# Attention outputs transposed in blocks, projections inside the attention loop, and six filler products per batch

**Profile.** The page is one execution under the profiler, slowest core; times in us unless marked ns, Lnnn a source line. Parts: engine busy times, 40 slices in busy tenths (PEclk is TensorE's granted clock), DMA queues, the critical chain, the costliest instruction groups (busy, mean ns, idle before and its releaser), DMA issues.

```text
span 570.1 us, 16164 instructions
## 1 busy us (share of the span) xinstructions
PE 486.7 (85%) x6242; PEld 329.4 (58%) x6242; DVE 366.6 (64%) x795; ACT 283.9 (50%) x530; POOL 269.1 (47%) x303
## 2 busy tenths in 40 slices
PE   8975699677978889859961799999999999999877
PEld 7863356335656656747851356666666666665455
DVE  3879672067688687736878576666666666666145
ACT  4556455224655565650340066655556666665153
POOL 9300260007567675660060388888866666563100
PEclk9997699899799898987955799999999999999989
DMA  8900145737477673230030265555555555553394
GB/s 240 248 1 1 51 163 181 140 77 165 117 153 166 151 168 94 73 85 1 0 138 30 74 200 204 193 205 199 200 207 191 200 196 198 189 189 126 110 282 115
DMA packets 44357, 81.53 MB, mean 143 GB/s; under 512 B 6129, under 2 KB 30593, under 8 KB 44289
## 3 DMA queue, kind: packets, MB, share of 16 engines
q0 software_dynamic: 14288, 52.31, 29.0%
q1 hardware_dynamic: 28880, 25.52, 17.2%
q10 hardware_dynamic: 1120, 2.71, 1.6%
HBM read 65.13 MB, written 14.93 MB: 140 GB/s over the span
## 4 chain that ended last, share of the span: by engine, by line
PE 62%; DVE 18%; DMA 9%; issue 5%; ACT 4%; POOL 1%; SPq 1%; POOLq 0%; ACTq 0%; DVEq 0%
PE ps L1561 19%; PE ps L1581 10%; PE ps L1447 7%; PE ps L1337 4%; DVE attended L1040 3%; PE ps L1571 3%; PE ps L1491 3%; DVE mx L1013 3%; DMA qk_scratch<-weights 2%; PE ps L1625 2%; PE ps L1283 2%; PE ps L1553 2%; PE ps L1351 2%; DMA arena<-y_scratch 1%; PE ps L1370 1%
## 5 line engine op out<-in xcount | busy, mean ns | idle before, releaser
L1561 PE MATMUL ps<-weights,shared_c 128*128 x516 | 125.2, 379 | 0.8 <-ACT shared_c L806 0.8
L755 ACT ACTIVATE arena<-ps,shift 128x512 f32<-128x512 f32 x64 | 40.3, 680 | 67.3 <-PE ps L1351 67.3
L1561 PEld LDWEIGHTS ps<-weights,shared_c 128*128 128x128 f16 x516 | 47.0, 98 | 41.7 <-issue 1.1
L811 ACT COPY arena<-ps 128x1024 f16<-128x1024 f16 x43 | 43.5, 1012 | 50.7 <-PE ps L1571 50.7
L1581 PE MATMUL ps<-weights,arena 128*128 x516 | 64.8, 274 | 2.4 <-ACT arena L811 2.4
L1013 DVE TENSOR_REDUCE mx<-ps 128x8 f32<-128x1024 f32 x32 | 38.4, 1201 | 38.1 <-PE ps L1351 37.9
L606 POOL DMA_INDIRECT y_scratch<-shared_c,dst_i x43 | 43.0, 1000 | 40.8 <-DVE shared_c L1190 35.7
L1581 PEld LDWEIGHTS ps<-weights,arena 128*128 128x128 f16 x516 | 45.9, 97 | 26.0 <-issue 19.3
L579 POOL DMA_INDIRECT shared_c<-x_scratch,src_i x43 | 40.8, 949 | 37.0 <-DVE tab L1173 24.5
L572 POOL TENSOR_TENSOR weights<-stage,weights 128x512 f16<-128x512 f32 x24 | 27.9, 1161 | 58.9 <-ACT weights L748 58.7
L591 POOL DMA_INDIRECT arena<-in_b,tab x43 | 47.1, 1096 | 13.1 <-issue 13.1
(11 more groups left out here) (226 smaller groups left out, 1028.7 us busy)
## 6 DMA issues: line engine op xcount, KB each, us to landing
stage<-in_L_ffn_W POOLq DMA_DIRECT2D x24, 256.0 KB, 3.5
weights<-in_L_ffn_W POOLq DMA_DIRECT2D x24, 256.0 KB, 4.1
arena<-qk_scratch SPq DMA_DIRECT2D x32, 141.0 KB, 4.1
weights<-in_patches SPq DMA_DIRECT2D x8, 384.0 KB, 10.6
x_scratch<-shared_c SPq DMA_DIRECT2D x3, 768.0 KB, 3.7
qk_scratch<-weights ACTq DMA_DIRECT2D x4, 564.0 KB
qk_scratch<-weights SPq DMA_DIRECT2D x4, 564.0 KB
arena<-qk_scratch SPq DMA_DIRECT2D x32, 70.5 KB, 4.3
```

Source lines behind the costliest of these rows:

```text
L755: nc.scalar.activation(pe_all[:, HALF * r + q:HALF * (r + 1):2, 0:P], bank(2 + r).rearrange("p (j k) -> p j k", j=HQ), ACT.Exp, bias=shift ...
L811: nc.scalar.copy(sT[:, t.z, :, :, :].rearrange("p s m n -> p (s m n)"), bank(2).bitcast(fp16)).then_inc(a_sT, 1)
L1561: last = mm(o, xt[:, z, x, k, :], wres[:, s, bass.ds(e, 1), c:c + HID].rearrange("p e n -> p (e n)"), start=(k + x + s == 0), stop=(k == K ...
```

**Old kernel.**

| what | before |
|---|---|
| time, median of 3 | 576.06 us (575.7 to 579.1) |
| the profiled execution's own time | 571.95 us |
| its span | 570.1 us |
| TensorE busy, granted clock over the span | 486.7 us (85%), 0.925 |
| VectorE busy | 366.6 us (64%) |
| ScalarE busy | 283.9 us (50%) |
| GpSimd busy | 269.1 us (47%) |

**Reference program.**

```python
def reference(x, txt, ...):                      # x (16,3,128,128), txt (16,77,256)
    h = tokens_of_patches(x)                     # 16 batches x 64 tokens x 256
    h = concatenate([h, txt], axis=1)            # 141 tokens a batch, 2256 in all
    h = h + attn(layernorm(h))
    h = h + ffn(layernorm(h))                    # 8 experts, top 2, then Wf
    return h

def attn(x):                                     # 16 heads of 16
    q, k, v = heads(x @ wq + bq), heads(x @ wk + bk), heads(x @ wv + bv)
    att = where(causal, einsum('bhqd,bhkd->bhqk', q, k) / 4, -inf)
    y = einsum('bhqk,bhkd->bhqd', softmax(att), v)
    return y.transpose(0, 2, 1, 3).reshape(b, t, 256) @ wp + bp
```

**Change tried.**

- Tiles are laid out so that each image tile holds the 64 image tokens of two batches, and each text tile 128 consecutive rows of the flattened text. `segments` gives the pieces of a tile by batch.
- The values of each head get a 17th column of ones (`PW = HD + 1`), so one product gives outputs and softmax sum; the products with `dsel` are gone. Even and odd heads go to different columns of PSUM.
- VectorE transposes the outputs in 32 x 32 blocks out of PSUM (`take_outputs`), inverts the sums (one per query and head), multiplies, and transposes in blocks again into `aT`.
- Thirteen of 18 tiles are projected inside the loop over batches, each once its last batch has been normalised, with the residual sum and its statistics on VectorE. The other five come after the loop, and the norms of all tiles after these.
- Six filler products of 256 columns into columns of PSUM that hold nothing at that time stand in front of each batch's max-row product, from the third batch's on (`fill_wait(6)`).
- One multiply in the maxima is written as scalar_tensor_tensor; copies of values and of the transposed input take one instruction in place of two for an image tile.
- The order of some loads, the store of a text tile in pieces, and the order of the experts' weights follow the layout.

```diff
+    def segments(i):
+
+        if i < NI:
+            return [(2 * i + x, 0, IMG, IMG * x) for x in range(2)]
+        found, at = [], P * (i - NI)
+        end = min(at + P, B * TXT)
+        while at < end:
+            n = min(TXT - at % TXT, end - at)
+            found.append((at // TXT, IMG + at % TXT, n, at - P * (i - NI)))
+            at += n
+        return found
...
+    READY = sorted(range(NT), key=lambda i: (last_batch(i), i))
...
-        PW = 3 * HD
-        VW = H // 2 * PW
-        LATE = 4
+        PW = HD + 1
+        VW = H * PW
+        OW = 2 * HD
+        LATE = 5
...
-        Vm_flat = sb("Vm", [P, LATE * VW])
+        Vm_flat = sb("Vm", [P, LATE * VW + HD])
         Vr_flat = sb("Vr", [P, 2 * VW])
-        Vl = sb("Vl", [P, NV, H // 2, PW])
-        v_groups = [t.rearrange("p (b h w) -> p b h w", h=H // 2, w=PW) for t in (weights[:, 0:(B - LATE) * VW], Vm_flat[:, :], Vr_flat[:, :])]
...
-        attended = sb("attended", [P, 2 * D])
-        rd = attended[:, 0:2 * T].rearrange("p (r q) -> p r q", r=2)
+        QB = (T + 31) // 32
+        attended = sb("attended", [P, 2 * 2 * QB * OW])
+        by_query = attended[:, :].rearrange("p (r q b w) -> p r q b w", r=2, q=2, w=OW)
+        xn_flat = xn[:, :, :].rearrange("p z d -> p (z d)")
+        shares = xn_flat[:, 0:2 * QB * OW].rearrange("p (r b w) -> p r b w", r=2, w=OW)
+        rd = xn_flat[:, 2 * QB * OW:2 * QB * OW + 4 * QB].rearrange("p (r q b) -> p r q b", r=2, q=2)
...
+        taken = []
+        for b in range(B):
+            n = len(taken) - taken.count(None)
+            taken.append(n if n < NT and b - 2 >= last_batch(READY[n]) else None)
+        EARLY = len(taken) - taken.count(None)
...
-        def accumulated(r, j):
-
-            return ps[32 * j:32 * j + 32, 512 * (6 + r):512 * (7 + r)]
+        def accumulated(r, q, j):
+
+            o = 512 * (6 + r) + 32 * QB * q
+            return ps[32 * j:32 * j + 32, o:o + T]
...
-                for k in range(KD):
-                    last = nc.scalar.copy(flat_tile(xnT[:, 0, :, :], i)[:, k], tile_flat(bank(2 + n % 2, D), i)[:, k])
+                for part in range(parts_of(i)):
+                    last = nc.scalar.copy(flat_tile(xnT[:, 0, :, :], i, part), tile_flat(bank(2 + n % 2, D), i, part))
                 last.then_inc(a_xT, 1)
...
-                for q in range(2):
-                    last = nc.scalar.copy(dst[:, :, 2 * HD * q:2 * HD * q + HD],
-                                          bank(6 + n % 2, D)[0:m, :].rearrange("p (h w) -> p h w", w=2 * HD)[:, :, HD * q:HD * (q + 1)])
-                last.then_inc(a_v, 1)
+                nc.scalar.copy(dst[:, :, 0:HD], bank(6 + n % 2, D)[0:m, :].rearrange("p (h w) -> p h w", w=HD)).then_inc(a_v, 1)
...
-                link(V.tensor_tensor(mx[:, 1, :].rearrange("p (a j) -> p a j", j=4), mxl[:, :].unsqueeze(2).to_broadcast([P, 4, 4]),
-                                     jmask[:, :].unsqueeze(1).to_broadcast([P, 4, 4]), ALU.mult))
+                link(V.scalar_tensor_tensor(out=mx[:, 1, :].rearrange("p (a j) -> p a j", j=4), in0=mxl[:, :].unsqueeze(2).to_broadcast([P, 4, 4]),
+                                            scalar=1.0, in1=jmask[:, :].unsqueeze(1).to_broadcast([P, 4, 4]), op0=ALU.mult, op1=ALU.mult))
...
-            def invert_sums(b):
+            def take_outputs(b):
                 dve.wait_ge(p_pv, b + 1)
-                V.reciprocal(rd, both[:, :, T:2 * T]).then_inc(d_rc, 1)
+                V.transpose(attended[:, :].rearrange("p (r n) -> p r n", r=2), both[:, :, 0:2 * QB * 32]).then_inc(d_tk, 1)
 
             def normalise(b):
-                dve.wait_ge(d_rc, b + 1)
-                V.tensor_tensor(tile_order(aT, b, 0), both[:, :, 0:T - LAST].rearrange("p r (a c) -> p r a c", c=8),
-                                rd[:, :, 0:T - LAST].rearrange("p r (a c) -> p r a c", c=8), ALU.mult)
-                V.tensor_tensor(tile_order(aT, b, 1), both[:, :, T - LAST:T], rd[:, :, T - LAST:T], ALU.mult).then_inc(d_at, 1)
+                dve.wait_ge(d_tk, b + 1)
+                link(V.reciprocal(rd, by_query[:, :, :, :, HD]))
+                for r in range(2):
+                    last = V.tensor_tensor(shares[:, r].rearrange("p b (q d) -> p q b d", q=2), by_query[:, r, :, :, 0:HD],
+                                           rd[:, r].unsqueeze(3).to_broadcast([P, 2, QB, HD]), ALU.mult)
+                link(last)
+                V.transpose(aT[:, :, IMG * b:IMG * (b + 1)], shares[:, :, 0:2])
+                o = B * IMG + TXT * b
+                V.transpose(aT[:, :, o:o + 32 * (QB - 2)], shares[:, :, 2:QB]).then_inc(d_at, 1)
 
             dve.wait_ge(c_const, 1)
+            dve.wait_ge(c_hb, 1)
+
+            def add_residual(n):
+                i, m = READY[n], tile_rows(READY[n])
+                dve.wait_ge(p_pj, n + 1)
+                V.tensor_tensor(h[0:m, i, :], bank(5 if n < EARLY else (0, 1, 6, 7)[n % 4], D)[0:m, :], h[0:m, i, :], ALU.add).then_inc(d_r, 1)
+
+            def residual_stats(n):
+                dve.wait_ge(d_r, n + 1)
+                V.bn_stats(st[:, READY[n], 0, :], h[:, READY[n], :]).then_inc(d_pr, 1)
+
             for part in range(3):
                 maxima(0, part)
             keep_maxrows(0)
@@ -1057,35 +1107,33 @@
                 if b + 1 < B:
                     keep_maxrows(b + 1)
                 if b:
-                    invert_sums(b - 1)
+                    take_outputs(b - 1)
+                if taken[b] is not None:
+                    add_residual(taken[b])
                 if b + 2 < B:
                     maxima(b + 2, 1)
                 if b:
                     normalise(b - 1)
+                if taken[b] is not None:
+                    residual_stats(taken[b])
                 if b + 2 < B:
                     maxima(b + 2, 2)
-            invert_sums(B - 1)
+            take_outputs(B - 1)
             normalise(B - 1)
 
 
-            dve.wait_ge(c_hb, 1)
-            def residual_stats(i):
-                dve.wait_ge(d_r, i + 1)
-                V.bn_stats(st[:, i, 0, :], h[:, i, :]).then_inc(d_pr, 1)
-
+            for n in range(EARLY, NT):
+                add_residual(n)
+                if n > EARLY:
+                    residual_stats(n - 1)
+            residual_stats(NT - 1)
...
+            def fill_wait(n):
+
+                for _ in range(n):
+                    mm(bank(5, D), onesb[:, :], identb[:, :].unsqueeze(1).to_broadcast([P, 2, P]), start=True, stop=True)
+
             def weigh(b, q):
 
                 z = b % NV
                 if q == 0:
                     if b:
-                        pe.wait_ge(d_at, b)
+                        pe.wait_ge(d_tk, b)
                     pe.wait_ge(s_v[z], 16 * (b // NV + 1))
                 pe.wait_ge(a_ex, 5 * b + (3, 5)[q])
 
-                def product(r, c, n, values, weights):
+                for r in range(2):
                     for j in range(HQ):
                         hd = HALF * r + 2 * j + q
-                        last = mm(accumulated(r, j)[:, c:c + n], values(hd), weights[:, hd, 0:n],
-                                  start=(q == 0 and c == 0), stop=(q == 1 and c == T + P), tile_position=(0, 32 * j))
-                    return last
-
+                        mm(accumulated(r, q, j), value_cols(b, hd), pe_all[:, hd, :], start=(q == 0), stop=False, tile_position=(0, 32 * j))
                 for r in range(2):
-                    product(r, 0, T, lambda hd: values_of(b)[:, hd // 2, HD * q:HD * (q + 2)], pe_all)
-                    product(r, T, T, lambda hd: dsel[:, q, :], pe_all)
-                for r in range(2):
-                    product(r, P, TL, lambda hd: Vl[:, z, hd // 2, HD * q:HD * (q + 2)], pk)
-                    last = product(r, T + P, TL, lambda hd: dsel[:, q, :], pk)
+                    for j in range(HQ):
+                        hd = HALF * r + 2 * j + q
+                        last = mm(accumulated(r, q, j)[:, P:T], Vl[:, z, PW * hd:PW * hd + OW], pk[:, hd, :], start=False,
+                                  stop=(q == 1), tile_position=(0, 32 * j))
                 last.then_inc(p_pv if q else p_pv0, 1)
 
+            def project(n):
+                i = READY[n]
+                m = tile_rows(i)
+                if n < EARLY:
+                    pe.wait_ge(d_at, last_batch(i) + 1)
+                if n >= EARLY + 4:
+                    pe.wait_ge(d_r, n - 3)
+                o = bank(5 if n < EARLY else (0, 1, 6, 7)[n % 4], D)
+                for k in range(KD):
+                    last = mm(o[0:m, :], aT[:, k, P * i:P * i + m], wp[:, k, :], start=(k == 0), stop=(k == KD - 1))
+                last.then_inc(p_pj, 1)
+
+            keep_warm(6, 1)
             keep_warm(7, 8)
             for b in range(2):
                 for part in range(3):
@@ -1469,12 +1531,18 @@
                 if b + 2 < B:
                     scores(b + 2, 0)
                 if b + 1 < B:
+                    if b:
```

(121 more changed lines are left out.)

**Effect.** Slower: a run takes 1.7% more time than it did.

| | before | after |
|---|---|---|
| time, median of 10 | 576.01 us (570.77 to 579.19) | 586.44 us (582.88 to 588.02) |
| ratio to before | | 1.0168 (95% interval 1.0128 to 1.0208) |
| span of the profiled execution | 570.1 us | 580.4 us |
| TensorE busy | 486.7 us | 480.9 us |
| VectorE busy | 366.6 us | 376.0 us |

The kernel is 10.4 us slower, where 20 us less were forecast. To place the 10.3 us between the two spans, I cut each at instructions that both have. The loop is measured from the first to the last of the 16 instructions that take the attention outputs out of PSUM: the reciprocal before, the block transpose after. What lies behind it is measured from there to the comparison against `tend`, with which the table of the experts' tiles is made.

What follows compares the result with a forecast made beforehand. The prediction took the loop to be bound by a ring between TensorE and VectorE. From 576 us it took 8 in the loop, 11 behind it and 1 before the attention: 556 us, with 546 to 568 us holding it 8 times in 10.

Steps and rivals of the forecast that it cites:

- 8 us won in the loop: Loop over batches: 0.5 us expected from each of 16 batches, 8 us.
- 11 us behind it: Behind the loop: 14 us from 13 projections gone, less a TensorE gap of an estimated 3 us, net 11 us.
- 1 us ahead of it: Before the attention: the larger copies give 1 us at most.
- a ring between TensorE and VectorE: Loop over batches: bound by waits between these two engines, not by one engine alone.
- TensorE's work hardly changes: Loop: 0.7 us in each of two halves per batch goes; a 0.9 us projection (13 batches) and 0.6 us fillers come.
- The outputs released sooner: Loop: attention outputs released over 1 us sooner, before the multiply; 0.5 us expected from each of 16 batches.
- VectorE's new operations: Loop: PSUM transpose 0.8 us; small reciprocal, two multiplies, two transposes 1.3 us together; residual sum and statistics 0.4 us each.
- the forecast's way to the slower side: Loop: VectorE stalls beside GpSimd, residual work delays maxima; 0.8 us a batch, 578 us; over 1% slower: chance 0.04.
- a price that the rewritten multiply would lower: Loop, VectorE: the 0.38 us multiply at L1021 becomes shorter.
- Thirteen projections were to give 14 us: Behind the loop: 13 of 18 projections go away, at 1.07 us of TensorE each, giving 14 us.
- the new order to cost 3: Behind the loop: all statistics stand before every norm, opening an estimated 3 us TensorE gap that projections used to fill.
- priced at 0.6 us a batch of work: Loop, TensorE: six fillers, each put at half of a projection product's 0.22 us, 0.6 us a batch.

**Why the prediction was wrong.**

The prediction was 556 us, from 8 us won in the loop, 11 us behind it and 1 us ahead of it. The kernel took 586.4 us against 576.0 before: the loop lost 14.0 us, the stretch behind it won 5.6, the start was level, and 1.8 us went in the stretch from the table of the experts' tiles to the end. So the forecast was 30 us too low: 22 of them in the loop, 5.4 behind it, 1 ahead of it and 1.8 at the end.

**The main cause, in two parts of like size in the kernel's time.** First, thirteen projections, with their residual sums and statistics, were put into a loop that is a ring between TensorE and VectorE: each waits for the other in turn, once a batch or more. With all projections behind the loop and all else as in the change, the loop took 115.3 us in place of 135.9, and the stretch behind it grew by only 11.7 us; the kernel took 575.6 us in place of 586.4. Second, in 13 of 16 batches a tiny VectorE instruction of the maxima, a multiply by a mask or the split of the maxima behind it, both with two inputs in SBUF, waited about 1 us or more for a subtraction on GpSimd to end (the hold-up). With GpSimd writing zeros, not subtracting, which leaves the low halves of the expert weights out of the result, the kernel took 575.2 us; the same edit gave the kernel before no measurable gain (574.2 against 575.0 us). With both removed it took 567.9 us, and the two costs in the loop, 20.6 and 8.7 us taken alone, added up within about 2 us.

**The step that failed: the projections in the loop were charged at nothing, because "TensorE's work hardly changes".** The forecast set the products taken away (an estimated 1.4 us a batch) against the fillers and a projection (0.6 and 0.9 us), as a sum of one engine's work, though its first sentence had said that no one engine bounds the loop. The work did hardly change: from 140 to 240 us TensorE was busy for 86.0 us before and 79.4 after, an estimated 7.0 and 7.2 us a batch. What counts is where it stands. In the chain of waits of after a projection stands between half of the weighing and the next scores, with no other step of the chain beside it, for 1.06 us or, where the granted clock was 0.54, for 1.96, and the statistics add 0.3 us on VectorE. Measured it is 20.6 us for 13 batches, 1.6 us each, where the forecast had charged nothing net.

**What looks right and is luck.** The outputs released sooner were to give 8 us in the loop. With the projections left behind the loop, and hold-up and fillers in place, the loop took 115.3 us against 121.9 before, 6.6 us less. That is a larger gain less a cost that was not counted: with GpSimd's subtraction also left out of both kernels the loop took 108.7 against 122.9 us, 14.2 us less. How much of this comes from the sooner release, and how much from the products of ones that are gone, no run separates. VectorE's new operations were priced well, within 0.3 us (transpose out of PSUM 0.83 us for 0.8; reciprocal, multiplies and transposes 1.56 us for 1.3).

**The hold-up.** VectorE's wait for GpSimd and the residual work were the forecast's way to the slower side: 0.8 us a batch, 13 us of loop, 578 us in all, with a chance of 0.04 for anything over 1% slower. The loop came out 0.9 us a batch longer, close to that; the chance was far too small. But the wait was looked for in the new multiplies and transposes, and those were not held (the multiplies of 128x160 lie between 311 and 327 ns). What was held was an old instruction on the maxima, 5.6 us in all before and 19.6 after. The profile before had the sign: the mask multiply's mean was 0.38 us where most took 0.17, and one took 1.59. I took that mean as a price that the rewritten multiply would lower; it is a wait, which depends on the phase between two engines, and by the timelines the change moved the phase so that nearly every batch met it. What was held cost 8.7 us of the loop, and 6.6 us with the projections behind it.

**Behind the loop.** Thirteen projections were to give 14 us, the new order to cost 3. The projections gave 11.7 us. The order cost 6.1: with all 18 projections behind the loop it took 71.9 us from the last taking of outputs out of PSUM to the table of the experts' tiles, against 65.8 in the old order. The wait for all statistics and norms is 3.6 us (TensorE's last projection ends at 276.7, the first transposes start at 280.3), near the estimate. The rest goes with the clock, which the forecast left out: in after the granted clock was 0.53 from 280 to 300 us, close to the lower level of 1.2 GHz, and the mean of a logit product was 335 ns against 278 before. In the two windows of after, the columns are the stretch in us, busy time of TensorE, weight loads, VectorE, ScalarE and GpSimd with counts, the granted clock, the share of the DMA engines and GB/s:

```profile
260.00:280.00 20.00, 11.35 (x143) 8.12 (x142) 10.21 (x47) 7.32 (x14) 7.00 (x8) 0.83 0.18 51
280.00:300.00 20.00, 19.53 (x98) 18.61 (x99) 7.78 (x27) 10.28 (x21) 6.20 (x2) 0.53 0.11 40
```

In the chain of before a tile's transposes and logits took from 0.62 us, in after 1.17 us. From 260 to 280 us TensorE was busy for 11.4 us in after, and for 18.4 in the kernel before, at a granted clock of 0.94. That this thinner work at the loop's end lowered the clock was not tried.

**At the end.** The forecast had no term for the stretch behind the table. It took 252.3 us against 250.5, and from 252.3 to 254.8 us in all six kernels with the new tiles. In the chain of after the last store in it is issued in pieces from 570.2 us and lands at 575.7; in that of before TensorE works until 567.1. That the store of a text tile in pieces is the cause was not tried.

**The fillers.** They were priced at 0.6 us a batch of work. They cost 7.5 us where VectorE is not held up (575.2 with them, 567.7 without), standing in the chain for 0.83 us a batch, and give 9.2 us where it is (586.4 with, 595.7 without): without them the granted clock of the loop was 0.79 in place of 0.94, and the held-up time was no longer.

**What to carry to other kernels.**

Where engines wait for each other in a ring, charge each moved instruction by its place in the ring, not by its engine's sum: a projection with its residual sum and statistics cost 1.6 us a batch inside and had cost 0.9 us outside. Where the mean of an instruction is twice its usual duration, as 0.38 us against 0.17 here, look for what it waits for before work is moved, since a change elsewhere can make a rare meeting one in nearly every batch (over 1 us in 1 of 16 batches before, in 13 of 16 after). Measure fillers again when a wait beside them is removed: here they turned from a gain of 9.2 us into a cost of 7.5.

**What the runs showed of the hardware.**

A VectorE instruction on 16 elements with two inputs in SBUF took 1.52 to 1.70 us when it began inside a DMA issue of GpSimd that was followed by a subtraction of 1.17 us, and ended 0.04 us behind the subtraction.

Where in the issue it begins decides. In the four kernels with the subtraction, mask multiplies and the splits behind them that began from 0.05 us ahead of the start of such an issue to 0.19 us behind it took 0.20 us at most (58 of 58, from 125 to 260 us), and those that began 0.25 us or more behind it took 1.42 us or more (34 of 34). With a memset in the subtraction's place, 35 of the same instructions began 0.22 to 0.65 us behind the start of an issue, and none took over 0.19 us; mask multiplies that began inside the memset took 0.17 us.

So GpSimd's subtraction, which reads SBUF, holds VectorE from 0.2 to 0.5 us ahead of its own start in the profile when it stands directly behind a DMA issue; the memset and the DMA issue alone do not. Where a subtraction followed a wait for ScalarE instead, two multiplies of 128x160 ended 0.12 us behind its start and were not held (from 179.41 to 179.97 us in after, the subtraction from 179.85).
